# Layer norms in sets of rows inside the output product, and the last stage's preparation moved to other places and engines

### What does this kernel compute?

```python
x = x + _L0_xattn_ref(_layernorm(x), ctx_512, ...)   # stage a0
x = x + _L0_ffn_ref(_layernorm(x), ...)              # stage moe
x = x + _L1_xattn_ref(_layernorm(x), ctx_512, ...)   # stage a1
x = x + _L1_ffn_ref(_layernorm(x), ...)              # stage ffn

def _L1_ffn_ref(x, W_up, W_gate, W_down):            # D = 1024, experts' width 4096
    def ternary_quant(w):
        scale = jnp.mean(jnp.abs(w)) + EPS
        return jnp.clip(jnp.round(w / scale), -1.0, 1.0) * scale
    wu, wg, wd = map(ternary_quant, (W_up, W_gate, W_down))
    hidden = jax.nn.silu(x @ wu.T) * (x @ wg.T)
    return hidden @ wd.T
```

### What was edited?

The diff does seven things. (1) Each layer norm works in sets of tiles; the sets behind an attention are tiles 0 to 3, 4 to 5 and the last. The first two sets' variances, and the tiles 0 to 2, are made between the last additions of the output product, and the transposes of the first two tiles stand ahead of the fold. (2) One eviction takes a whole tile (1024 columns) where there were two halves. (3) At the start the constants are loaded after two tiles of x, and the first context loads wait for x. (4) In the mixture's end, additions and layer norm of a1 interleave, and a1's first weight fold stands ahead of the layer norm. (5) The last stage's thresholds are made ahead of a1's last output product, the first two chunks are compared and quantised inside it, and the first weights are loaded earlier. (6) The low half of the hidden values is made on VectorE, a step behind, instead of GpSimd. (7) The first four down products of a block run over 14 of the 16 chunks before the last two chunks are ready. The buffers are placed anew for this.

```diff
+        BEHIND = ((0, 4), (4, MT - 1), (MT - 1, MT))
+        LN_SETS = {"a0": ((0, 3), (3, MT - 1), (MT - 1, MT)), "moe": BEHIND, "a1": ((0, 4), (4, MT)), "ffn": BEHIND}
...
+        def ln_vector(dve, p, k, taken):
+            lo, hi = LN_SETS[p][k]
             dve.wait_ge(sem(taken[0]), taken[1])
-            for m in range(MT):
+            for m in range(lo, hi):
                 nc.vector.bn_aggr(mv[:, m, :], bn[:, m, :, :]).then_inc(sem("ln_agg"), 1)
...
+        def ln_tensor(pe, p, then=None, fold=None):
             for m in range(MT):
+                if fold and m == 2:
+                    fold()
                 pe.wait_ge(sem("ln_hn"), ln_count(p, "hn", m + 1))
...
+                eng.wait_ge(sem("ln_tp"), ln_count(p, "tp", m + 1))
+                src = PS[:, ln_bank(m):ln_bank(m) + 2, :].rearrange("p h (c t) -> p (h c) t", c=4)[:, :, 0:w]
+                if dst is xh:
+                    nc.scalar.activation(xh[0][:, :, m * P:m * P + w], src, ACT.Copy, scale=XS).then_inc(sem(f"{p}_hi"), 1)
+                else:
+                    nc.scalar.activation(dst[:, :, m * P:m * P + w], src, ACT.Copy).then_inc(sem("ln_ev"), 1)
...
-            sp.dma_start(cst[:, :], A["consts"]).then_inc(sem("cst_in"), 16)
+                if m == 1:
+                    sp.dma_start(cst[:, :], A["consts"]).then_inc(sem("cst_in"), 16)
...
             pool.wait_ge(sem("cin_zero"), 2)
+            for i in range(-(-MT // 2)):
+                pool.wait_ge(sem(f"x_in{i}"), 16 * min(2, MT - 2 * i))
             for b in range(2):
                 prep_load(pool, b)
...
+                if ly == 1 and not more:
+                    pe.wait_ge(sem("f_ts"), 1)
+                    nc.tensor.matmul(PS[:, 7, 0:3], ones, tsum[:, :], start=True, stop=True).then_inc(sem("f_tot"), 1)
                 for n in range(2 * MT):
...
+        def low_rows(dve, m):
+            w, cols = TW[m], slice(m * P, m * P + TW[m])
+            dve.wait_ge(sem("ffn_hi"), m + 1)
+            src = PS[:, ln_bank(m):ln_bank(m) + 2, :].rearrange("p h (c t) -> p (h c) t", c=4)[:, :, 0:w]
+            nc.vector.scalar_tensor_tensor(xh[1][:, :, cols], src, XS, xh[0][:, :, cols],
+                                           ALU.mult, ALU.subtract).then_inc(sem("ln_ev"), 1)
...
+                following = ("moe", "ffn")[ly]
+                if last and ly == 1:
+                    ffn_scales(dve)
                 for n in range(2 * MT):
...
+                    if last and n == 9:
+                        ln_vector(dve, following, 0, ("a_stat", NSTAT * hg + 2 * ly + 8))
+                    if last and n in (10, 11, 12):
+                        ln_tile(dve, following, n - 10)
+                    if last and n == 12:
+                        ln_vector(dve, following, 1, ("a_stat", NSTAT * hg + 2 * ly + NSTAT))
+                    if last and ly == 1 and n in (5, 7):
+                        quantise_up_gate(dve, 0, (n - 5) // 2, (n - 5) // 2)
...
+            body(g0 + HG - 1, last=True)
+            following = ("moe", "ffn")[ly]
+            for m in range(3, MT - 1):
+                ln_tile(dve, following, m)
+            if ly == 1:
+                low_rows(dve, 0)
             for nh in range(2):
                 dve.wait_ge(sem("a_fold"), 2 * ly + nh + 1)
...
+            ln_vector(dve, following, 2, ("a_stat", NSTAT * HG * (ly + 1) + 2 * ly + 2))
+            ln_tile(dve, following, MT - 1)
...
+            (lo, hi), rest = LN_SETS["a1"]
+            for m in range(lo, hi):
+                add_up(m)
+            ln_vector(dve, "a1", 0, ("m_stat", 2 * hi))
+            for m in range(lo, hi):
+                ln_tile(dve, "a1", m)
+                if m >= 1 and rest[0] + m - 1 < MT:
+                    add_up(rest[0] + m - 1)
+            ln_vector(dve, "a1", 1, ("m_stat", 2 * MT))
+            for m in range(*rest):
+                ln_tile(dve, "a1", m)
...
         def ffn_sync(sp):
-            sp.wait_ge(sem("a_folded"), 4)
+            sp.wait_ge(sem("a_f"), 12 * HG)
             sp.wait_ge(sem("ab_done"), 24 * HG)
...
                 with dve.Fori(1, EB // 2 - 1) as i:
                     for q in range(2):
-                        quantise(blk, 2 * i + q + 1, 1 - q)
+                        quantise(dve, blk, 2 * i + q + 1, 1 - q)
                         hidden(blk, 2 * i + q, q)
+                        low(blk, 2 * i + q - 1, 1 - q)
...
                 with pool.Fori(0, EB // 2 - 1) as i:
                     for q in range(2):
                         greater(2 * i + q + 2 + blk * EB, q)
-                        low(blk, 2 * i + q, q)
...
+                for done, ahead in (("f_hid", 1), ("f_hi", 2), ("f_lo", 2), ("f_qd", 2)):
+                    pe.wait_ge(sem(done), EB * (blk + 1) - ahead)
+                for n in range(4):
+                    down(blk, n, range(EB - 2))
+                for done in ("f_hi", "f_lo", "f_qd"):
+                    pe.wait_ge(sem(done), EB * (blk + 1))
+                for n in range(len(down_steps(blk))):
                     if n >= 8:
                         pe.wait_ge(sem("f_add"), 2 * MT * blk + n - 7)
...
+                    down(blk, n, range(EB - 2, EB) if n < 4 else range(EB)).then_inc(sem("f_dn"), 1)
...
+                if p == "a1":
+                    att_tensor(pe, 1, ("fold",))
+                ln_tensor(pe, p, then=(lambda m: logits(pe, m)) if p == "moe" else None,
+                          fold=(lambda ly: lambda: att_fold(pe, ly))(("moe", "ffn").index(p)) if p in ("moe", "ffn") else None)
```

More of the change, by code:

```diff
@@ L336, in build @@
         gw = p2.put("gw", [P, 2, MAX_TILES])
[L338 to L342, removed]
+        py = Plan(nc, w_base + 8 * W2_N, w_base + 12 * W2_N)
         bdt = py.put("bdt", [P, D])
         GTt = py.put("GTt", [P, TPAD])
+        py5 = Plan(nc, free_start, free_end)
+        yl = [py5.put(f"yl{m}", [P, D]) for m in range(5)]
+        yl += [py.put(f"yl{m}", [P, D]) for m in range(5, MT)]
         assert py.at <= w_base + 8 * W2_N + 4 * W2_D
@@ L363, in build @@
         cd2 = pf.put("cd2", [P, 1])
-        phn = pf.here()
-        hnf = [phn.put(f"hnf{i}", [P, D]) for i in range(2)]
-        hh = [pf.put(f"hh{i}", [P, EB, T], F16) for i in range(2)]
+        hh = [pf.put("hh0", [P, EB, T], F16)]
+        assert pf.at <= kv_at
+        pf.at = kv_at
+        gtq = [pf.put(f"gtq{i}", [P, 3, D], F16) for i in range(2)]
+        wq = [pf.put(f"wq{i}", [P, 2, KC, P], F16) for i in range(2)]
+        hh.append(pf.put("hh1", [P, EB, T], F16))
         tailf = pf.put("tailf", [P, D])
+        phn = Plan(nc, qc_at, kv_at)
+        hnf = [phn.put(f"hnf{i}", [P, D]) for i in range(MT - 1)]
         NSTAT = 2 * MT - 2
@@ L400, in ln_tile @@
             if m >= rooms:
-                dve.wait_ge(sem("ln_tp"), ln_count(p, "tp", 2 * (m - rooms + 1)))
+                dve.wait_ge(sem("ln_tp"), ln_count(p, "tp", m - rooms + 1))
             nc.vector.tensor_scalar(HN[p][m % rooms][:, :], X[:, m, :], mv[:, m, 0:1], rstd[:, m:m + 1],
                                     ALU.subtract, ALU.mult).then_inc(sem("ln_hn"), 1)
-        def ln_tensor(pe, p, then=None):
+        def ln_tensor(pe, p, then=None, fold=None):
             for m in range(MT):
+                if fold and m == 2:
+                    fold()
                 pe.wait_ge(sem("ln_hn"), ln_count(p, "hn", m + 1))
[L409 to L415, removed]
+                if m >= 2:
+                    pe.wait_ge(sem("ln_ev"), ln_count(p, "ev", m - 1))
+                for c in range(KC):
+                    mm = nc.tensor.transpose(PS[:, ln_bank(m) + c // 4, c % 4 * P:(c % 4 + 1) * P],
+                                             HN[p][m % len(HN[p])][:, c * P:(c + 1) * P], ident)
+                mm.then_inc(sem("ln_tp"), 1)
                 if then and m >= 1:
@@ L421, in ln_scalar, with deviation @@
         def ln_scalar(eng, p, dst, pad=False):
-            eng.wait_ge(sem("ln_var"), ln_count(p, "var", 1))
-            nc.scalar.activation(sd[:, :], ve[:, :], ACT.Sqrt).then_inc(sem("ln_sd"), 1)
+            def deviation(k):
+                lo, hi = LN_SETS[p][k]
+                eng.wait_ge(sem("ln_var"), ln_count(p, "var", 2 * k + 1))
+                nc.scalar.activation(sd[:, lo:hi], ve[:, lo:hi], ACT.Sqrt).then_inc(sem("ln_sd"), 1)
+            ahead = {"a0": (0, 1, 4), "moe": (0, 0, 3), "a1": (0, 2), "ffn": (0, 0, 2)}[p]
             for m in range(MT):
+                for k in range(len(ahead)):
+                    if ahead[k] == m:
+                        deviation(k)
                 w = P if pad else TW[m]
[L426 to L434, removed]
+                eng.wait_ge(sem("ln_tp"), ln_count(p, "tp", m + 1))
[4 more added lines that the diff above has]
+                    nc.scalar.activation(dst[:, :, m * P:m * P + w], src, ACT.Copy).then_inc(sem("ln_ev"), 1)
         def prep_sync(sp):
@@ L933, in body, with att_fold, att_scalar @@
                     mm.then_inc(sem(f"{p}_op"), 1)
```

(147 more changed lines are left out.)

113 lines of the change are left out of this document (36 added, 77 removed).

### What did one profiled run look like?

One profiled execution on the slowest core, in us unless ns is written; L12 is line 12 of the kernel. 1 busy time (PEld: TensorE's weight loads), 2 busy tenths in 40 slices (PEclk: granted clock), 3 DMA queues, 4 the chain that ended last, 5 costly groups with the idle time before them and its releaser, 6 DMA issues.

```text
span 3802.5 us, 37822 instructions
## 1 busy us (share of the span) xinstructions
PE 3559.7 (94%) x14156; PEld 1754.5 (46%) x14157; DVE 1886.9 (50%) x1684; ACT 816.2 (21%) x1367; POOL 863.2 (23%) x778
## 2 busy tenths in 40 slices
PE   7899999999999779999999869999999998999999
PEld 4455455455445433333333335545455454554554
DVE  6785475466468431111111137548376385561661
ACT  1231131032022111111111125234152341220110
POOL 5600500310220022212222201000010001890880
PEclk9999999999999989999999989999999999999999
DMA  5621221121112196899779855335243240330320
GB/s 194 227 93 33 79 94 50 65 91 67 50 58 91 49 378 200 292 352 328 243 276 336 291 192 182 107 137 168 93 162 127 97 147 34 133 132 1 133 99 35
DMA packets 90622, 562.48 MB, mean 148 GB/s; under 512 B 10808, under 2 KB 12984, under 8 KB 76560
## 3 DMA queue, kind: packets, MB, share of 16 engines
q1 hardware_dynamic: 56320, 450.79, 31.0%
q0 software_dynamic: 30880, 93.75, 9.3%
q10 hardware_dynamic: 3312, 16.37, 1.2%
HBM read 523.13 MB, written 41.40 MB: 148 GB/s over the span
## 4 chain that ended last, share of the span: by engine, by line
PE 67%; DMA 14%; DVE 7%; POOL 6%; issue 4%; ACT 2%; SPq 0%; POOLq 0%; DVEq 0%; ACTq 0%
PE PS L781 12%; PE PS L795 12%; PE PS L928 9%; PE PS L1586 7%; DMA acc_d<-ysb,sidxc 5%; POOL gtq L1882 4%; PE PS L1963 4%; PE PS L663 4%; PE PS L1610 3%; PE PS L680 3%; DMA bias<-in_b 3%; DMA stg<-in_F 2%; PE PS L918 2%; DMA hs<-h_d,idxc 2%; PE PS L758 1%
## 5 line engine op out<-in xcount | busy, mean ns | idle before, releaser
L795 PE MATMUL PS<-Sb,kvN 128*128 128x400 f32 (+1 forms) x1536 | 543.5, 504 | 2.6 <-ACT Sb L1027 2.6
L781 PE MATMUL PS<-qc,kvT 128*128 128x400 f32 x1536 | 530.1, 502 | 14.7 <-DMA kvT<-kvT_d 5.4
L1586 PE MATMUL PS<-W,hT 128*64 128x512 f32 x2208 | 513.6, 608 | 19.0 <-DMA bias<-in_b 18.6
L781 PEld LDWEIGHTS PS<-qc,kvT 128*128 128x128 f32 x1536 | 291.4, 191 | 242.5 <-ACT Sb L1036 8.8
L1174 POOL TENSOR_TENSOR qrope<-rt,rt 128x400 f32<-128x400 f32 x192 | 206.4, 1096 | 792.2 <-DVE rt L1081 792.2
L1675 DVE TENSOR_TENSOR gu<-PS,bias 128x512 f32<-128x512 f32 x69 | 47.7, 691 | 665.0 <-PE PS L1586 665.0
L795 PEld LDWEIGHTS PS<-Sb,kvN 128*128 128x128 f32 (+1 forms) x1536 | 285.3, 192 | 199.1 <-issue 7.7
L1936 PE MATMUL PS<-xh,wq 128*128 128x400 f16 x2048 | 353.9, 334 | 19.1 <-DVE wq L1812 18.2
L1882 POOL TENSOR_SCALAR gtq<-stg,thr 128x1024 f16<-128x1024 f32 x96 | 311.4, 3257 | 114.7 <-DMA stg<-in_F 114.6
L928 PE MATMUL PS<-wb,ctxl 128*128 128x512 f32 x768 | 331.7, 593 | 4.7 <-ACT ctxl L951 4.7
L1114 DVE TENSOR_REDUCE mx<-Sb 128x400 f32<-128x2400 f32 x64 | 270.8, 4232 | 104.8 <-ACT Sb L1036 104.8
(11 more groups left out here) (271 smaller groups left out, 3550.8 us busy)
## 6 DMA issues: line engine op xcount, KB each, us to landing
W<-in_W SPq DMA_DIRECT2D x34, 4096.0 KB, 14.7
W<-in_W SPq DMA_DIRECT2D x34, 2048.0 KB, 9.7
kvT<-kvT_d SPq DMA_DIRECT2D x64, 768.0 KB, 5.7
kvN<-kvN_d SPq DMA_DIRECT2D x64, 768.0 KB, 4.2
stg<-in_F SPq DMA_DIRECT2D x32, 1536.0 KB, 6.5
absin<-in_F POOLq DMA_DIRECT2D x48, 512.0 KB, 3.9
hn<-in_F POOLq DMA_DIRECT2D x48, 512.0 KB, 3.8
wb<-in_WB SPq DMA_DIRECT2D x8, 2560.0 KB, 9.3
```

Source lines behind the costliest of these rows:

```text
L781: mm = nc.tensor.matmul(PS[:, lc % 3, 0:GW], kvT[b % 2][:, dc, lc * P:(lc + 1) * P], qc[:, dc, b, :], start=dc == 0, stop=dc == CC - 1)
L795: mm = nc.tensor.matmul(PS[:, value_bank(b) + dc, 0:GW], kvN[b % 3][0:k, lc, dc * P:(dc + 1) * P], Sb[b % 3][0:k, lc, :], start=lc == 0, s ...
L1586: mm = nc.tensor.matmul(PS[g * BS:(g + 1) * BS, 2 + u % 2, :], hT2[k][:, c, half * BS:(half + 1) * BS], W2[:, q, o:o + N1], start=c == 0, ...
```

### How long did it take before?

| what | value |
|---|---|
| profiled execution, its span | 3804.21 us, 3802.5 us |
| busy: TensorE, VectorE, ScalarE, GpSimd | 3559.7, 1886.9, 816.2, 863.2 us |
| first transpose of a0 starts | 21.7 us |
| a0's output product ends, the fold starts, first transpose of moe starts | 1289.1, 1290.4, 1296.5 us |
| wait ahead of a1's first transpose | 23.9 us, until 2225.7 |
| a1's output product ends, the fold starts, first transpose, first up product of ffn | 3208.6, 3209.9, 3217.8, 3236.1 us |
| up and gate products of ffn on TensorE | 353.9 us for 32 chunks |
| granted clock, share of full speed, 1308 to 1345 and 3217.8 to 3233 us | 0.66, 0.72 |

### Faster or slower?

The kernel now needs 1.3% less time.

The changed kernel takes 3754.68 us in the median (3749.97 to 3759.5), the kernel before beside it 3800.8 us. The ratio is 0.987 (95% interval 0.9853 to 0.9886), so 1.3% faster, about 46 us. Timed once more, beside other runs of the kernel before, it gave 0.9876 (0.9859 to 0.9893).

What follows compares the result with a forecast made beforehand. TensorE was taken to wait at every stage change, and GpSimd to fill the last stage's loop. Savings of 8 + 8 + 6 + 11 + 11 + 7 = 51 us turn 3801 into 3750 us, range 3728 to 3780.

Steps and rivals of the forecast that it cites:

- The loop: Last stage's loop: GpSimd is full at 11.54 us a chunk against TensorE's 11.06; moving the low half saves about 7 us.
- the staging buffer's round: Last stage's loop: compare 9.9, quantise 5.9, load 6.5 us make 22.5 per two chunks, 11.3 each, limiting the gain.
- A second step: Last stage's loop: TensorE's own pace was taken as 11.06 us a chunk.
- The start: First layer norm: working in sets of rows pipelines loading with transposing; 8 us saved of about 22 us of waits.
- The second norm: Layer norm before the routing: with six tiles normalised early, the routing starts about 8 us sooner.
- The second attention: Third layer norm: adding pipelined with transposing saves 6 us; part may go back to key loads awaiting the last sum.
- The last stage's start and ends: Last stage: earlier first product, 9 us plus 2 in its pipeline's start; block-end waits of 12.0 us filled, 11 saved.
- The forecast way to slower: Last stage's loop: VectorE misses each chunk by 2 us, 32 chunks cost 64, time near 3814 us; slower had chance 0.04.

### Why was the prediction right, and where only in sum?

The main cause of the 46 us is the last stage, 38.2 of the 46.8 us between the two spans, and in it the loop: GpSimd made the comparisons of a chunk (9.9 us) and the low half of the hidden values (1.7 us), so the period was 11.54 us where TensorE needs 10.84. With only the low half moved to VectorE, and everything else as before, the kernel took 3775.57 us instead of 3798.43, and its last stage 543.3 us instead of 566.4: 23 of the 46 us. Of the other half, the filled block ends are worth 7.7 us by the trace (with the split down products undone, the last stage takes that much longer; the kernel's time, 3756.54 us, cannot be told from the changed one's), and the earlier start of the stage 7.3 us (20.3 us behind the output product instead of 27.6). What is left of the last stage, 38.2 - 23.1 - 7.7 = 7.4 us, no run measures alone. By the timelines 4.8 us of it lie in the first block, which took 178.2 us with the low half alone and 173.4 with the first chunks prepared ahead as well, and most of the rest at that block's end. No run undoes the sets of the second, third or fourth layer norm; what they gave is read from the two kernels' timelines.

The forecast of 3750 us was right by 5 us, and its terms were not; errors of both signs met, so the close sum is luck in part. What it had right is where the gain lies: more than half of its sum stood in the last stage, whose loop it held to be filled by GpSimd.

- **The loop, 7 us forecast, 22.1 measured** (two blocks of 187.2 and 181.7 us became 173.4 each). The low half alone gave 17.3 of these (178.2 and 173.4 us), the chunks prepared ahead 4.8. The step that failed is the staging buffer's round, reckoned as 9.9 us of comparison, 5.9 of quantisation and 6.5 of load, 22.5 us per two chunks, which would have bound at 11.3 us a chunk. (The three add up to 22.3, which by the same working leaves some 12 us and not 7.) Those durations came from a loop in which GpSimd never stood and the two engines lengthened each other: the first quantisation of nearly every chunk began beside the low half on GpSimd and took 2.62 us, where it takes 1.28 beside an idle GpSimd. With the low half gone from GpSimd, three comparisons take 8.7 to 9.3 us, three quantisations 3.8 to 5.4 (2.48 + 1.28 and 3.22 + 2.13) and the load 6.6, 19 to 21 us in all, under the 21.7 of two chunks on TensorE. A second step was too small as well: the prediction took the 353.9 us of products, 11.06 a chunk, as TensorE's own pace, but without waits they took 346.8. Of the 22.1 us, 15.0 are waits and 7.1 are these shorter products.
- **The start, 8 us forecast, 2.5 measured.** The first transpose did start 8.9 us earlier (12.8 us instead of 21.7), but VectorE still does all statistics, three sets and seven tiles in order, and two buffers make it wait for TensorE (1.4 and 1.3 us); the last tile's transposes start at 26.9 us. With the old start put back (one set of seven tiles, the constants behind x, the context loads at once), the first product starts 3.7 us later than in the changed kernel.
- **The second norm, 8 us forecast, 3.8 measured.** The prediction had six tiles normalised early. VectorE had two of them done about when the product ended, at 1296.1 us; the other four followed from 1297.4 us on, and behind them the fold's sums, their statistics and a set of their own. The transposes of two tiles did come ahead of the fold, and the logits were transposed 16.9 us behind the product's end instead of 21.6.
- **The second attention, 6 us forecast, 3.8 lost** (3.0 in the second profile). The sums and the norm became 6.0 us shorter, and the first head group 9.8 longer. The forecast named the cause, loads that wait for the last sum, and took it for a part of the gain; it was more than all of it. With these loads issued early the group fell from 208.3 to 198.2 us and the kernel from 3758.65 to 3744.68.
- **The last stage's start and ends, 11 and 11 us forecast.** The start brought 7.3 us, where 9 were reckoned, and the prepared chunks 4.8, where 2 were. The ends gave about 16 us: the 12.0 of waits, 3.0 of slower products just behind them (5.9 and 6.4 us became 4.7 each) and a wait of 0.9 ahead of the second block. The low half's move alone gave 5.8 of these, and the split products 7.7.
- **The forecast way to slower**, low halves on VectorE that miss each chunk by 2 us, did not come: they take about 1 us each, and VectorE's quantisations became cheaper by more than that (182 us of busy time became 144, the low halves add 33).

The moved start and the second norm give little that a single execution can show: a0, unchanged between its first and fourth output product, took 910.3 to 920.3 us in profiles with the same code.

### What carries over to other kernels?

Before moving work off a full engine, do not reckon the new period with the old durations: where two engines lengthen each other's instructions, giving one of them idle time can make the other faster too: here two quantisations fell from 4.68 to 3.22 and 2.48 us. Nor is the busy time of an engine that waits in each round its own pace: here the products of a chunk took 11.00 us between waits and 10.84 without them. Where a stage is made to start earlier, list every load that it needs in its first microseconds and what releases each of them; a load that still waits for the old event gives the gain back, and the lower clock behind the wait takes more. A saving that was summed over stages should be checked stage by stage, since a right total can hide wrong terms of both signs.

### What did the runs show of the hardware?

VectorE's quantisation, which reads two tiles in SBUF, and GpSimd's instructions lengthen each other, and in these traces it is mostly the one that begins later that loses. A quantisation took 1.28 us with GpSimd standing, 2.03 to 2.13 where it was the first to begin beside a running comparison, 1.27 where it followed another beside that same comparison, and 2.62 where it began beside the low half. A comparison took 2.83 us undisturbed, and as much where two quantisations began inside it; it took 3.27 where one was still running at its start, and 3.81 in the kernel before, where one that had begun beside the low half was still running at its start and two more began in it. The Trainium skill, page "SBUF — State Buffer", section "Who interferes with whom", says that a VectorE instruction with two inputs in SBUF contends with a GpSimd instruction that reads SBUF. The traces agree that they contend. The same section has the pair of ports as an exclusive lock; a later instruction that waited for the whole of the earlier one would have lost more than the 0.8 us that a quantisation lost beside a comparison of 2.84 us which had begun 0.2 us earlier.

TensorE's granted clock in a stretch with short waits differs from one execution to the next: with TensorE busy for 16.2 of 20 us in the same code, the granted share was 0.83, 0.91 and 1.00 in three executions. Behind the waits of 2.6 and 3.4 us in the second attention of the changed kernel it was at the lower of its two levels, 1.2 GHz, for 10 us on end in one profile; in the second profile of the same kernel the two windows below were granted 0.66 each. The rows give the stretch and its length, the busy time and count of TensorE, weight loads, VectorE, ScalarE and GpSimd, the granted clock, the DMA share and GB/s:

```profile
2240.00:2250.00 10.00, 5.52 (x18) 2.58 (x16) 0.57 (x1) 1.01 (x2) 0.00 (x0) 1.00 1.00 407
2250.00:2260.00 10.00, 8.12 (x37) 4.21 (x39) 1.15 (x2) 1.47 (x4) 0.00 (x0) 0.50 0.04 14
```

TensorE was busy for 5.5 us of the first window, waiting for weights, and in the second it was granted half.
